# Where the records of the edges are gathered: 116 of 784 chunks moved from the opening of layer 0 into its edge pass

**Profiler page.** The page is one execution under the profiler, slowest core; times in us unless marked ns, Lnnn a source line. Parts: engine busy times, 40 slices in busy tenths (PEclk is TensorE's granted clock), DMA queues, the critical chain, the costliest instruction groups (busy, mean ns, idle before and its releaser), DMA issues. The chain is left out here.

```text
span 10817.2 us, 96939 instructions
## 1 busy us (share of the span) xinstructions
PE 6470.2 (60%) x28182; PEld 4884.3 (45%) x28182; DVE 4868.7 (45%) x13417; ACT 2048.0 (19%) x5036; POOL 4478.6 (41%) x4412
## 2 busy tenths in 40 slices
PE   0001226999986855555655555444946787875399
PEld 0000015888864433334433333334834666664366
DVE  7561127888864522223332222452132666666333
ACT  0000003444432300000110000112211222222222
POOL 0546754666630066664026666202021666661000
PEclk9997558999997977777867777666976788887599
DMA  0001003333310233332013333104931233230000
GB/s 12 6 1 29 4 6 90 83 83 83 83 48 7 92 93 92 93 92 64 13 44 93 92 93 93 35 0 141 315 98 32 79 80 80 80 80 27 6 14 21
DMA packets 404417, 697.24 MB, mean 64 GB/s; under 512 B 154143, under 2 KB 267784, under 8 KB 403421
## 3 DMA queue, kind: packets, MB, share of 16 engines
q0 software_dynamic: 206848, 480.68, 16.5%
q1 hardware_dynamic: 197076, 210.68, 6.1%
HBM read 631.46 MB, written 59.47 MB: 64 GB/s over the span
## 5 line engine op out<-in xcount | busy, mean ns | idle before, releaser
L631 PE MATMUL sum_sum<-sum_rows,sum_hot 128*125 128x256 f32 x3520 | 1324.5, 541 | 1192.5 <-issue 466.3
L647 POOL DMA_INDIRECT att_rows<-el_table,dst_order_row x1520 | 1588.6, 1045 | 1071.5 <-issue 352.5
L631 PEld LDWEIGHTS sum_sum<-sum_rows,sum_hot 128*125 128x125 f32 x3520 | 900.0, 268 | 1617.3 <-issue 513.9
L595 POOL DMA_INDIRECT sum_rows<-rel_table,src_order_row x880 | 841.9, 957 | 1092.1 <-ACTq L586 683.2
L595 POOL DMA_INDIRECT sum_rows<-el_table,dst_order_row x880 | 841.8, 957 | 950.3 <-ACTq L586 542.2
L550 POOL DMA_INDIRECT dst_order_record<-records,dst_order_row x784 | 814.4, 1039 | 590.0 <-PEq L454 297.4
L608 DVE TENSOR_TENSOR gnn_acc<-gnn_acc,sum_sum 125x256 f32 x440 | 184.4, 419 | 1869.9 <-DMA ffn0e_w<-in_L_ffn_eW_dram 603.1
L1120 PE MATMUL att_sum<-att_rows,att_hot 128*125 128x265 f32 x1280 | 500.9, 557 | 221.9 <-ACT att_part L1187 217.1
L1120 PEld LDWEIGHTS att_sum<-att_rows,att_hot 128*125 128x125 f32 x1280 | 348.9, 286 | 333.1 <-issue 240.2
L647 POOL DMA_INDIRECT dst_order_record<-el_table,dst_order_row x240 | 268.9, 1120 | 463.1 <-SPq L947 299.8
L789 PE MATMUL att_found<-gnn_to_dst,att_hot_t 125*128 x1760 | 437.5, 392 | 5.7 <-ACT att_hot_t L838 5.7
(11 more groups left out here) (774 smaller groups left out, 12768.7 us busy)
## 6 DMA issues: line engine op xcount, KB each, us to landing
block_w<-in_L_ffn_W_dram SPq DMA_DIRECT2D x112, 512.0 KB, 6.3
block_w<-in_L_ffn_W_dram SPq DMA_DIRECT2D x56, 1024.0 KB, 6.0
att_rows<-el_table,dst_order_row POOLq DMA_INDIRECT x1520
rel_table<-open_st SPq DMA_DIRECT2D x25, 784.0 KB
sum_rows<-rel_table,src_order_row POOLq DMA_INDIRECT x880
sum_rows<-el_table,dst_order_row POOLq DMA_INDIRECT x880
dst_order_record<-records,dst_order_row POOLq DMA_INDIRECT x784
pairs<-zeros SPq DMA_DIRECT2D x1, 7168.0 KB
```

What stands on the lines that cost most here:

```text
L595: nc.gpsimd.indirect_dma_start(rows[l][:, g, :], None, table, bass.IndirectOffsetOnAxis(ap=o["row"][:, k:k + 1], axis=0)).then_inc(s[f"row ...
L631: last = nc.tensor.matmul(sums[u % SUMS][:, 0:D], hot[u % HOTS][:, g, :], rows[l][:, g, :], start=(g == 0), stop=(g == G - 1))
L647: nc.gpsimd.indirect_dma_start(rows[l][:, g, 0:width], None, table, bass.IndirectOffsetOnAxis(ap=o["row"][:, k:k + 1], axis=0)).then_inc(s ...
```

**Old kernel.**

| what | us |
|---|---|
| time, median of 3 runs (10820.21 to 10832.55) | 10822.29 |
| the profiled execution: its time, its span | 10819.02, 10817.2 |
| GpSimd's gathers of records, L550: 784, 1.039 each | 814.4 |
| GpSimd's gathers of rows, L647: 1520 in layers 0 and 3, 1.045 each | 1588.6 |

**Computes.**

```python
xn = _layernorm(x, axis=-1)
# _L0_gnn_ref, over the edges src -> dst, in essence
el, er = xn @ W_src + b_src, xn @ W_dst + b_dst
e = leaky_relu(el[src] + er[dst], 0.2) @ attn
p = softmax of e over the edges with the same dst
out = segment_sum(p * el[src], dst)
# needed later, by destination (layers 2 and 3)
deg = segment_sum(edge_weight, dst); loop = segment_sum(edge_weight1, dst); n = segment_sum(1, dst)
```

**Change tried.**

- The opening gathers 388 chunks (to 668) in place of 504. The remaining 116 are issued by GpSimd in the edge pass, behind the row gathers of each unit, five in every eight units, until all 784 are there.
- GpSimd waits, ahead of the row gathers of a unit, for the four records that hold its source numbers. The source number is stored as an integer in the record's first lane, and the row gathers take their offsets from the record itself.
- `unpack_records` is gone. VectorE copies the 24 repeated units inside the edge pass, one in each turn from unit 188 on, in two copies each (the source number, the other three lanes). The cast of the numbers becomes an integer copy behind the pass, in the short phase `degrees`.

```diff
--- before.py
+++ after.py
@@ -38,6 +38,7 @@
 REC_LANES = 8
 SHARES = (14, 190, 30, 6, 8, 18, 14)
 EARLY = sum(SHARES)
+OPENING = EARLY + 388
 
 
 
@@ -152,7 +153,7 @@
                 v = nc.vector
                 v.memset(rec[:, :, 3], 1.0).then_inc(s["packed"], 1)
                 dve.wait_ge(s["loaded"], 48)
-                v.tensor_copy(rec[:, :, 0], src_i[:]).then_inc(s["packed"], 1)
+                v.tensor_copy(rec[:].bitcast(I32)[:, :, 0], src_i[:]).then_inc(s["packed"], 1)
                 v.tensor_copy(rec[:, :, 1], parts["weight"][:]).then_inc(s["packed"], 1)
                 v.tensor_copy(rec[:, :, 2], parts["attr"][:]).then_inc(s["packed"], 1)
 
@@ -556,23 +557,6 @@
     return lambda pool: fetch_records(nc, pool, o, sum(SHARES[:n]), sum(SHARES[:n + 1]))
 
 
-def unpack_records(nc, c, o):
-
-    with phase(nc, "unpack", "chain") as s, nc.Block() as block:
-        @block.vector
-        def _(dve):
-            v = nc.vector
-            own = Chain(dve, s["chain"])
-            for lane in range(REC_LANES):
-                dve.wait_ge(o["fetched"][lane], 16 * (CHUNKS_S // REC_LANES))
-            for b in range(TILES - 1):
-                at = dve.value_load(o["again"][0:1, b:b + 1], min_val=0, max_val=CHUNKS_S - G)
-                to = CHUNKS_S + b * G
-                last = v.tensor_copy(o["record"][:, to:to + G, :], o["record"][:, bass.ds(at, G), :])
-            own(last)
-            own(v.tensor_copy(o["row"][:], o["record"][:, :, 0]))
-
-
 def build_sums(nc, c, tag, table, o, w, acc):
 
 
@@ -681,10 +665,11 @@
         score, near, p = [[sb(f"{n}{l}", [P, G]) for l in range(2)] for n in ("score", "near", "p")]
         new, fall, corr = [[sb(f"{n}{l}", [R, 1]) for l in range(2)] for n in ("new", "fall", "corr")]
         top, best = sb("top", [R, TILES, 1]), sb("best", [R, 1])
+        src = o["record"][:].bitcast(I32)
         turn_p, found, spread_p, place_p = ps("turn_p", [R, G * P]), ps("found", [P, G, D]), ps("spread_p", [R, G * P]), ps("place_p", [P, 512])
         sums = [ps(f"sum{l}", [R, 512]) for l in range(2)]
         names = ["loaded", "cleared", "hot_ready", "turned", "hot_t_ready", "mask_ready", "found", "picked", "scored", "spread", "topped", "placed", "near_ready",
-                 "corr_ready", "p_ready", "scaled", "summed", "added", "chain"] + [f"rows_in{l}" for l in range(LANES_A)]
+                 "corr_ready", "p_ready", "scaled", "summed", "added", "repeated", "chain"] + [f"rows_in{l}" for l in range(LANES_A)]
         with phase(nc, "att0", *names) as s, nc.Block() as block:
             @block.sync
             def _(sp):
@@ -694,7 +679,22 @@
 
             @block.gpsimd
             def _(pool):
-                rows_of_unit(nc, pool, s, table, o, rows, W, LANES_A)
+                fetched = OPENING
+                for u in range(N):
+                    l = u % LANES_A
+                    if u >= LANES_A:
+                        pool.wait_ge(s["summed"], u - LANES_A + 1)
+                    if u < UNITS_1:
+                        for k in range(u * G, u * G + G):
+                            pool.wait_ge(o["fetched"][k % REC_LANES], 16 * (k // REC_LANES + 1))
+                    else:
+                        pool.wait_ge(s["repeated"], u - UNITS_1 + 1)
+                    for g in range(G):
+                        nc.gpsimd.indirect_dma_start(rows[l][:, g, 0:W], None, table, bass.IndirectOffsetOnAxis(ap=src[:, u * G + g, 0:1], axis=0)
+                                                     ).then_inc(s[f"rows_in{l}"], 16)
+                    more = min(CHUNKS_S, OPENING + (u + 1) * 5 // 8)
+                    fetch_records(nc, pool, o, fetched, more)
+                    fetched = more
 
             @block.vector
             def _(dve):
@@ -749,8 +749,20 @@
                     v.scalar_tensor_tensor(to[:, 0:D + 1], to[:, 0:D + 1], corr[u % 2][:], sums[u % 2][:, 0:D + 1], ALU.mult, ALU.add)
                     v.tensor_tensor(to[:, D + 1:], to[:, D + 1:], sums[u % 2][:, W:S], ALU.add).then_inc(s["added"], 1)
 
+                def repeat(b):
+
+                    if b == 0:
+                        for lane in range(REC_LANES):
+                            dve.wait_ge(o["fetched"][lane], 16 * (CHUNKS_S // REC_LANES))
+                    at = dve.value_load(o["again"][0:1, b:b + 1], min_val=0, max_val=CHUNKS_S - G)
+                    to = slice(CHUNKS_S + b * G, CHUNKS_S + b * G + G)
+                    v.tensor_copy(src[:, to, 0], src[:, bass.ds(at, G), 0])
+                    v.tensor_copy(o["record"][:, to, 1:], o["record"][:, bass.ds(at, G), 1:]).then_inc(s["repeated"], 1)
+
                 make_hot(0)
                 for u in range(N + 2):
+                    if 0 <= u - UNITS_1 + 8 < TILES - 1:
+                        repeat(u - UNITS_1 + 8)
                     if u + 1 < N:
                         make_hot(u + 1)
                     if 1 <= u <= N:
@@ -2598,14 +2610,14 @@
 
     with nc.sbuf_tensor("gnn0_to_dst", [R, TILES, D], F32) as to_dst:
         m["to_dst"] = to_dst
-        open0(nc, c, m, I, dram, lambda pool: fetch_records(nc, pool, by_dst, EARLY, CHUNKS_S))
-        unpack_records(nc, c, by_dst)
+        open0(nc, c, m, I, dram, lambda pool: fetch_records(nc, pool, by_dst, EARLY, OPENING))
         with nc.sbuf_tensor("gnn0_acc", [R, TILES, D + 4], F32) as acc:
             build_attend0(nc, c, by_dst, dram["el0"], to_dst, I["L0_gnn_attn"], acc, dram["pairs"])
 
             def keep(v, own, act_step):
 
                 own(v.tensor_copy(m["deg3"][:], acc[:, :, D + 1:].rearrange("p t k -> p k t")))
+                own(v.tensor_copy(by_dst["row"][:], by_dst["record"][:].bitcast(I32)[:, :, 0]))
             bulk(nc, "degrees", keep)
             close0(nc, c, m, I, acc)
     experts0(nc, c, m, I)
```

**Effect.** The edit cost 0.73% of the run time.

| | before | after |
|---|---|---|
| time, us, median of 8 runs (lowest to highest) | 10820.56 (10818.11 to 10832.55) | 10899.94 (10884.53 to 10920.17) |
| ratio, 95% interval | | 1.0073 (1.0062 to 1.0084) |
| span of the profiled execution | 10817.2 | 10890.3 |

The account below looks back on a forecast made before the run. The prediction took the 504 gathers to bound layer 0's opening by slowing the other engines. Its terms, 86 + 20 - 20 - 5 - 3, saved about 78 us and gave 10744 us, range 10715 to 10795.

Parts of the forecast that it names:

- What bounds the opening: Layer 0's opening: the 504 gathers bound it by slowing the other engines, ScalarE's copies coming every 11.2 us instead of 1.72.
- The gain of the opening: Layer 0's opening: with 116 gathers fewer it ends near 1585 us instead of 1671, 86 us saved.
- the issue of the 116 gathers: GpSimd in the opening: without these gathers, at 1.25 us each, the issue ends 145 us earlier, at about 1396 us.
- the third group: Third group of five tiles in the opening: its first VectorE step comes at about 1425 us instead of 1438.6.
- the steps to the fourth and fifth group: Later tile groups of the opening: the fourth follows the third after about 62 us, the fifth after 56.5.
- The unpacking and its 24 repeats: Unpacking phase before the edge pass: 20 us saved, but its 24 copies return inside the pass and cost 20 us.
- They fit: GpSimd in the edge pass: five extra gathers in eight units need 6.25 us of 10.2 us of idle time.
- friction: An allowance of 3 us, taken off the forecast gain after the sum for the 116 gathers in the edge pass.
- The other side: Edge pass: GpSimd stalls ScalarE, 186 units grow by 0.78 us, 145 us in all, 10890 us; chance of slower 0.07.

**Why the prediction was wrong.**

I forecast 10744 us, a gain of 78, and the kernel became 79 us slower, at 10899.94.

**The main cause.** The 116 gathers of records that were moved into the edge pass lengthened its units 4 to 185 by 171 us over the 6.47 us that each takes before. With the same kernel and no gather of records in the pass these units had an excess of 0.6 us and the kernel took 10813.28 us, where the kernel before took 10818.47 on the same chip. The gathers cost that for the most part not by GpSimd's time: with an iota of 1.0 us in place of each gather the excess was 21.5 us and the kernel took 10830.66 us. They cost it by what they do to the signals of TensorE. In 1150 us of the pass VectorE waited 261 us for two of TensorE's products, against 137 before. In the timeline of a variant with 94 such gathers, the semaphores of three products whose ends lie 2.5 us apart were raised within 0.15 us of each other, up to 3.3 us late, as GpSimd's last gather landed. The products of an edge unit depend on each other through VectorE and ScalarE, so held signals lengthen the unit.

**What bounds the opening: right.** It was forecast that the gathers bound it by slowing the others. In the kernel before with a wait of 1.6 to 1.8 us behind every eighth gather of the opening, ScalarE's copies came every 1.72 us instead of every 11.2, and the dense work was over at 1230 us instead of 1671.

**The gain of the opening: right, and too small.** Forecast 86 us; the fifth and last group of tiles started 108 us earlier. The term that was too small is the issue of the 116 gathers: 145 us, at 1.25 us each. In the kernel before these 116 gathers, the last of the opening, took 164 us, since 48 of them run longer than 1.0 us, and the last gather came at 1374.6 instead of the 1396 forecast. So the third group ran out of its slow copies sooner (1404 instead of 1425); the steps to the fourth and fifth group came as forecast (61.5 and 56.4 us for 62 and 56.5).

**The unpacking and its 24 repeats: about right.** 20 us off and 20 back were forecast, the latter for copying the 24 repeated units inside the pass; 127 - 108 = 19 us went, and 17 came back (two copies of 0.24 and 0.17 us in a turn that is 7.09 us long instead of 6.47).

**"They fit": the step that failed.** I reckoned that five gathers in eight units need 6.25 us of 10.2 us of idle time, and put 3 us for friction. It measured 171. The sum treated the 1.57 us of idle behind each unit's four row gathers as spare, and the 171 us show that it was not. What that idle time does is in part argued: a gather of rows lands about 1.7 us behind its end, and one of records 1.0 to 1.5, so it was just enough for nearly all of them to land, once in 6.47 us. An extra gather leaves 0.7 to 1.3 us, and the runs of gathers without a pause of 1.4 us join, from 4 to 9, 14 and more. Late signals of the one product that was followed stood in such longer runs in the changed kernel and in the variants with 94 and 58 gathers, and never in the runs of 4. I had seen the same stall in the opening, where no gather ever waits, and had charged it to the opening alone.

**The other side.** The sentence on the strongest way to a slower time had 145 us in the pass and 10890 us, from units that grow until today's idle time is kept. That came within 10 us, partly by luck: the units cost 171 us instead of 145, and the opening gave 22 us more than forecast. The stall was the right one, but the units didn't grow evenly: 88 of 182 took more than 6.9 us, the longest 3.8 us more than before. Its chance, 0.07, was far too low, as the opening already showed what a GpSimd without a pause does. The same sentence had GpSimd 96% occupied. That comes out of the mean gather of 1.045 us and 0.30 us of issue; the sum that said "they fit" leaves 3.95 us in eight units, which is 92%, so it took the gathers as shorter than they are on average.

**The theory in between.** I then held that it would be enough if no two neighbouring units had an extra gather. With one in every second unit, 94 in all, the kernel took 10871.88 us, as if each gather had a price. With 58, five in sixteen units, it took 10804.79 us, and each cost 0.97 us instead of 1.62 (about 1.5 at the median, as the profiled run with 94 was 15 us above it). The pause gets shorter behind every extra gather, whether or not the next unit has one too, and why the price differs isn't known.

**What stays open.** How the gathers hold up TensorE's signals isn't shown, nor why it takes about nine in a row. In the opening one signal came through for every nine gathers (11.2 us). Three of the 35 late signals of the changed kernel lie in runs of 5, and in the variant with the iotas most runs of 12, with pauses of 0.7 to 1.3 us, held nothing. That it is the landing which frees the signals is suggested by the times in the pass, and the opening speaks against it as the whole account: there the signals stayed late for some 24 us after the last gather had been issued, though its data were in after 2.4 us. It looks as if a long stream left something behind that the landing doesn't clear. Nine and 1.4 us describe these traces and are no rule. A variant that moves all 116 gathers and still leaves pauses long enough wasn't tried, so in the pass it isn't shown that pauses alone would cure it, as they did in the opening. The last 10 us behind the pass are unexplained; single runs of the changed kernel lie up to 36 us apart.

**What to carry to other kernels.**

An engine's idle time isn't spare only because the engine is idle. Before filling GpSimd's gaps between gathers, look at what lands and who is released in them, and look for a stage of the same trace in which the gaps are already gone. If dense work crawls beside an unbroken stream of gathers and the signals of TensorE are what it waits for, let GpSimd wait for its own gather now and then: here 1.6 to 1.8 us behind every eighth freed the whole opening, for an issue that ended 105 us later (1646.0 instead of 1541.0), and the kernel gained 14 us.

**What the hardware showed that was not expected.**

- TensorE's semaphores can be raised long after its products end, while GpSimd issues gathers: 6.8 us late for the products that ScalarE copies in the opening before, at a pace of one per 11.2 us, and 3.3 us late in the pass of the variant with 94 gathers. Two other products of that opening (the transposes of L1236 and the product of L1591) had their signals 23 to 28 us late in the groups that the gathers ran beside. Signals of VectorE and ScalarE weren't late: the hand-over from VectorE to ScalarE and back in the opening cost 0.34 us at the same time.
- The lateness outlives the gathers. In the kernel before, the last gather of the opening is issued at 1540.96 and its data are in at 1543.4. Up to 1570 us no other transfer is under way, and yet ScalarE's copies go on at 8 to 10 us. Then three signals of TensorE come within 0.11 us (1565.84 to 1565.95), and from there on they are prompt:

```profile
1544.21 0.58 ACT L1443 COPY open_st<-open_unit 125x512 f32<-125x512 f32 x1 [8.81 <-remote]
1553.94 0.58 ACT L1443 COPY open_st<-open_unit 125x512 f32<-125x512 f32 x1 [9.14 <-remote]
1562.34 0.58 ACT L1443 COPY open_st<-open_unit 125x512 f32<-125x512 f32 x1 [7.82 <-remote]
1565.86 2.05 ACT L1443 COPY open_st<-open_unit 125x512 f32<-125x512 f32 x4 [2.93 <-remote]
1568.90 0.58 ACT L1443 COPY open_st<-open_unit 125x512 f32<-125x512 f32 x1 [0.99 <-PE open_unit L1475]
```

- The gathers themselves weren't behind. Those of records landed 1.0 to 1.5 us after their end, and outside VectorE's wide operations their issue kept to 1.25 us. In the middle of the pass the DMA share was 0.28 with the change and 0.31 before.
- A gather takes 2.55 us instead of 0.95 while VectorE multiplies a tile of 2560 columns by itself, two inputs from SBUF, and 0.95 beside a reduction over the same columns. In the timeline of the kernel with the pause behind every eighth:

```profile
1149.76 2.82 DVE L1576 TENSOR_TENSOR open_sq<-open_st 125x2560 f32<-125x2560 f32 x1
1150.85 2.55 POOL L550 DMA_INDIRECT dst_order_record<-records,dst_order_row  x1 [0.30 <-issue]
1152.61 2.82 DVE L1577 TENSOR_REDUCE open_hm<-open_sq 125x80 f32<-125x2560 f32 x1
1153.71 0.95 POOL L550 DMA_INDIRECT dst_order_record<-records,dst_order_row  x1 [0.31 <-issue]
```

The second gather starts 1.1 us into the reduction and isn't delayed. The Trainium skill ("SBUF — State Buffer", Who interferes with whom) says that a VectorE instruction with two SBUF inputs contends with a GpSimd instruction that reads SBUF, and that a reduction on trn2 never does. The trace agrees: 2.55 us beside the one, 0.95 us beside the other.
